# One bias matmul of 33 rows, another order at the joins and in the tail, and other first loads in a graph-attention kernel on 8 cores

**Trace summary.** One profiled execution on the slowest core, in us unless ns is written; L12 is line 12 of the kernel. 1 busy time (PEld: TensorE's weight loads), 2 busy tenths in 40 slices (PEclk: granted clock), 3 DMA queues, 4 the chain that ended last, 5 costly groups with the idle time before them and its releaser, 6 DMA issues.

```text
span 679.3 us, 18813 instructions; the slowest of 8 cores (677.3 to 679.3 us)
## 1 busy us (share of the span) xinstructions
PE 662.2 (97%) x7732; PEld 572.1 (84%) x7732; DVE 537.0 (79%) x1081; ACT 520.9 (77%) x912; POOL 73.7 (11%) x45
## 2 busy tenths in 40 slices
PE   7999999999999999999999999999899999998997
PEld 5666666666999999999998999999899999688754
DVE  6897888888898798798378999854989684689836
ACT  5564668887599989898659898971998879588714
POOL 0126545564000000000000000000000000000000
PEclk8999999999999999999999999999999999999999
DMA  8999998962344233343244445372656694000203
GB/s 247 302 309 331 280 281 268 333 224 94 125 157 110 95 110 93 112 110 100 89 124 140 124 142 145 99 240 57 167 183 215 173 215 152 1 18 25 81 22 124
DMA packets 30362, 105.57 MB, mean 155 GB/s; under 512 B 3381, under 2 KB 3893, under 8 KB 30150
## 3 DMA queue, kind: packets, MB, share of 16 engines
q1 hardware_dynamic: 30278, 104.38, 49.7%
HBM read 85.46 MB, written 18.91 MB: 154 GB/s over the span
## 4 chain that ended last, share of the span: by engine, by line
PE 81%; DVE 8%; ACT 4%; issue 3%; DMA 2%; SPq 0%; DVEq 0%; ACTq 0%
PE acc L699 28%; PE yb L617 14%; PE yb L619 14%; PE yb L618 14%; PE acc L612 2%; ACT m L835 2%; PE xT L612 2%; DVE prod L1133 1%; DVE m L1106 1%; DVE vals L1141 1%; DMA hT<-hT_by_tile 1%; DMA vals<-w_seq 1%; PE acc L682 1%; PE acc L683 1%; PE acc L684 1%
## 5 line engine op out<-in xcount | busy, mean ns | idle before, releaser
L835 ACT ACTIVATE m<-arow,bs 128x512 int8<-128x512 f32 x480 | 301.2, 709 | 7.5 <-DVE bs L1039 5.6
L699 PE MATMUL acc<-vals,m 128*128 128x130 f16 x3968 | 242.8, 220 | 2.9 <-DVE vals L1141 1.9
L699 PEld LDWEIGHTS acc<-vals,m 128*128 128x128 fp8e4 x3968 | 234.5, 98 | 5.3 <-DVE vals L1141 2.4
L617 PE MATMUL yb<-wy,hT 128*128 128x260 f16 (+1 forms) x512 | 133.6, 261 | 1.8 <-DVE bs L1039 1.7
L619 PE MATMUL yb<-wy,hT 128*128 128x260 f16 (+1 forms) x512 | 133.2, 260 | 0.0
L618 PE MATMUL yb<-wy,hT 128*128 128x260 f16 (+1 forms) x512 | 132.9, 260 | 0.0
L617 PE MATMUL yb<-wx,hT 128*128 128x195 f16 (+1 forms) x416 | 115.9, 279 | 3.3 <-DVE wx L1016 1.7
L618 PE MATMUL yb<-wx,hT 128*128 128x195 f16 (+1 forms) x416 | 115.9, 279 | 0.0
L619 PE MATMUL yb<-wx,hT 128*128 128x195 f16 (+1 forms) x416 | 115.8, 278 | 0.0
L854 ACT ACTIVATE vals<-prod 128x520 f16<-128x520 f32 x128 | 75.0, 637 | 35.4 <-DVE prod L1133 24.9
L1141 DVE SCALAR_TENSOR_TENSOR vals<-vals,prod 128x520 f16<-128x520 f16 x128 | 83.4, 694 | 6.6 <-ACT vals L854 6.6
(11 more groups left out here) (192 smaller groups left out, 899.1 us busy)
## 6 DMA issues: line engine op xcount, KB each, us to landing
hT<-hT_by_tile SPq DMA_DIRECT2D x87, 512.0 KB, 4.1
seq_y<-x SPq DMA_DIRECT2D x31, 512.0 KB, 9.5
hT_by_tile<-hT SPq DMA_DIRECT2D x20, 512.0 KB, 7.2
m<-adj SPq DMA_DIRECT2D x12, 512.0 KB, 9.6
arow<-a_by_head SPq DMA_DIRECT2D x16, 256.0 KB, 5.9
wst<-w_out SPq DMA_DIRECT2D x8, 512.0 KB, 6.5
hT_by_tile<-prod SPq DMA_DIRECT2D x6, 512.0 KB, 8.2
hT_by_tile<-hid SPq DMA_DIRECT2D x6, 512.0 KB, 6.8
```

The lines of the kernel that those rows point to most:

```text
L617: pe.matmul(y, left[:, 0, k, :], hi[:, k, c0:c1], start=k == 0, stop=False)
L699: i = pe.matmul(acc[:, it, m * 2 * DC:(m + 1) * 2 * DC], mask[:, j, it * P:(it + 1) * P], vals[:, u % V_SLOTS, j, m, 0:2 * DC], start=b == ...
L835: i = act.activation(m1s[m1_slot(u)][:, j, :].bitcast(I8), arow[:, h % AROW_SLOTS, :], ACT.Sign, bias=bs[:, h, b * BLK + j:b * BLK + j + 1])
```

**Timings so far.**

| | before |
|---|---|
| median of 3 runs | 681.81 us |
| lowest of the 3 | 680.81 us |
| profiled execution, own time | 681.12 us |
| its span (slowest core) | 679.3 us |
| TensorE busy | 662.2 us (97%) |
| VectorE busy | 537.0 us (79%) |
| ScalarE busy | 520.9 us (77%) |
| GpSimd busy | 73.7 us (11%) |

**Task.**

```python
h = relu(layernorm(x))                          # x is [4096, 1024]
seq = (h @ W_seq).reshape(N, 16, 64)            # 16 heads
s1, s2 = einsum(seq, a1), einsum(seq, a2)       # [16, 4096] each
scores = leaky_relu(s1[:, :, None] + s2[:, None, :], 0.2)
attn = softmax(scores + (1 - adj) * -65500, axis=-1)
hidden = einsum('hij,jhd->ihd', attn, seq).reshape(N, 1024)
out = x + elu(hidden @ W_out + b_out)
```

**Patch.**

- The bias row is loaded twice, into partitions 0 and 32 of a tile of 33 rows that GpSimd has zeroed. ScalarE rounds all 33 rows to float16, VectorE replaces row 32 by the low part, and one matmul against 33 rows of ones adds both parts. Before, two matmuls of one row each did it.
- At a join, `differences` is computed ahead of `take_y` and `take_b`; `finish` of a pair of heads comes later; splits of W's low parts and the sums on them come one item later on VectorE.
- In the tail the parts of the output projection of piece 0 go two by two behind three units; unit 54 is compared in three parts and earlier; the first mask of units 55, 56 and 57 is made in an earlier item than the second.
- The last tile's two short pieces are 384 and 128 columns wide instead of 256 and 256.
- First tiles: the second tile of x is loaded in two halves, with W's first piece between them; its first half's statistics are taken ahead of its second half's; the splits of W's parts stand in another order among the first evictions. One square root (scale group 6) moves one item later.

```diff
--- before.py
+++ after.py
...
 DC = DH + 1
-VROW = 136
+VROW, WROW = 136, 264
...
+BIAS_ROWS, LO_ROW = 33, 32
...
-AT_ONCE = 11
+AT_ONCE, ROOT_BEHIND = 11, 6
 SPREAD_IN = {t: q for q, tiles in SPREAD.items() for t in tiles}
 ROOTS, SCALED_LATER = {}, {}
 for i in range(4, len(SCALES)):
     q = SPREAD_IN[SCALES[i][-1]]
-    ROOTS.setdefault(q if i < AT_ONCE else q + 1, []).append(i)
+    ROOTS.setdefault(q if i < AT_ONCE and i != ROOT_BEHIND else q + 1, []).append(i)
...
-PIECES = [(t, 0, D) for t in range(IT - 1)] + [(IT - 1, 0, BANK), (IT - 1, BANK, 3 * BANK // 2), (IT - 1, 3 * BANK // 2, D)]
+OUT_BEHIND = {UNITS - 2 * NB - 1: (0, 1), UNITS - NB - 3: (2, 3), UNITS - NB - 1: (4, 5)}
+PIECES = [(t, 0, D) for t in range(IT - 1)] + [(IT - 1, 0, BANK), (IT - 1, BANK, D - P), (IT - 1, D - P, D)]
 FIRST_COMPARED = {0: range(16, 24), 1: range(18, 26), 2: [28 + j // 2 for j in range(BLK)], 4: (24, 25, 26, 26, 27, 27, 28, 30)}
 FIRST_COMPARED[3] = [T + 2] * BLK
-LATE_COMPARED = {52: 118, 55: 120, 53: 121, 56: 122, 57: 124, 54: 130, 58: 132, 59: 133, 60: 135, 61: 136, 62: 137, 63: 139}
+PARTS_COMPARED = {54: ((126, (7, 0, 1, 2, 3)), (127, (4, 5)), (128, (6,)))}
+LATE_COMPARED = {52: 118, 55: 120, 53: 121, 56: 122, 57: 124, 58: 132, 59: 133, 60: 135, 61: 136, 62: 137, 63: 139}
...
                 compared[n].append((u, j))
+        elif u in PARTS_COMPARED:
+            for n, js in PARTS_COMPARED[u]:
+                compared[n] += [(u, j) for j in js]
...
 ITEMS, AT, COMPARED, MASKED, MADE = plan()
-COMPARE_ORDER = [u for parts in COMPARED for u, j in parts if j == BLK - 1]
+FIRST_J, LAST_J = {}, {}
+for parts in COMPARED:
+    for u, j in parts:
+        FIRST_J.setdefault(u, j)
+        LAST_J[u] = j
+COMPARE_ORDER = [u for parts in COMPARED for u, j in parts if j == LAST_J[u]]
 TAIL = Q
+ONES_AHEAD = {124: 55, 126: 56, 127: 57}
+ONES_ORDER = []
+for n in range(len(ITEMS)):
+    ONES_ORDER += [u for u in MASKED[n] if u not in ONES_AHEAD.values()] + [ONES_AHEAD[m] for m in (n,) if m in ONES_AHEAD]
...
 W_AT |= {3 * T + n: (4, k) for k, n in enumerate((6, 8, 11, 14, 19, 22, 26, 29))}
-WA_AT = {n + 2: c for n, (c, k) in W_AT.items() if k == K - 1 and c < NP}
+WA_AT = {n + 3: c for n, (c, k) in W_AT.items() if k == K - 1 and c < NP}
...
         wx = sb("wx", [P, 2, K, COLS[0]], F16)
-        wy = sb("wy", [P, 2, K, COLS[1]], F16)
+        wy = sb("wy", [P, 2, K, WROW], F16)
...
         a_prod = sb("a_prod", [P, CH[0], DH])
-        ones_row = sb("ones_row", [1, P], F16)
+        ones_row = sb("ones_row", [BIAS_ROWS, P], F16)
...
         r_sb = (hT_f[:, 0:D], hT_f[:, D:2 * D], hT_f[:, 2 * D:3 * D], wy_f[:, 0:D])
-        bias = seq_y3[0:1, 0:D]
-        bias_parts = seq_y3[0:1, D:2 * D].bitcast(F16).rearrange("p (x d) -> p x d", x=2)
+        bias = seq_y3[0:BIAS_ROWS, 0:D]
+        bias_parts = seq_y3[0:BIAS_ROWS, D:3 * D // 2].bitcast(F16)
...
         o_ps = (yb[:, 0:2, :], xT[:, 0:2, :], acc[:, 0:2, :])
-        o_last = (acc[:, 2:3, :], acc[:, 3:4, 0:BANK // 2], yb[:, 0:1, 0:BANK // 2])
+        o_last = (acc[:, 2:3, :], acc[:, 3:4, 0:BANK - P], yb[:, 0:1, 0:P])
...
         w_loaded = [sem(f"w_loaded{n}") for n in range(len(FIRST_KS))]
-        x_begun = sem("x_begun")
+        x_begun, x1_begun = sem("x_begun"), sem("x1_begun")
...
         shares_made, weighted, hid_made = sem("shares_made"), sem("weighted"), sem("hid_made")
-        bias_loaded, bias_hi_made, bias_made = sem("bias_loaded"), sem("bias_hi_made"), sem("bias_made")
+        bias_zeroed, bias_loaded, bias_hi_made, bias_made = sem("bias_zeroed"), sem("bias_loaded"), sem("bias_hi_made"), sem("bias_made")
...
-                    sp.wait_ge(m1_made, UNITS - NB + t + 1)
+                    sp.wait_ge(m1_made, ONES_ORDER.index(UNITS - NB + t) + 1)
...
                 sp.dma_start(x_in[:, 0, D // 2:D], x[0:P, D // 2:D]).then_inc(x_loaded[0], 16)
-                load_x(1)
+                sp.dma_start(x_in[:, 1, 0:D // 2], x[P:2 * P, 0:D // 2]).then_inc(x1_begun, 16)
+                load_w(0)
+                sp.dma_start(x_in[:, 1, D // 2:D], x[P:2 * P, D // 2:D]).then_inc(x_loaded[1], 16)
                 for n, a in enumerate((a1, a2)):
                     sp.dma_start(a_rows[:, n * DH:(n + 1) * DH], a.rearrange("(o d) -> o d", o=1)).then_inc(a_loaded, 16)
-                for n in range(len(FIRST_KS)):
+                for n in range(1, len(FIRST_KS)):
...
                     if n == 3 * T + 4:
-                        sp.wait_ge(prod_made, products_of(1))
-                        sp.dma_start(bias, b_out.rearrange("(a d) -> a d", a=1)).then_inc(bias_loaded, 16)
+                        sp.wait_ge(bias_zeroed, 1)
+                        for row in (0, LO_ROW):
+                            sp.dma_start(bias[row:row + 1, :], b_out.rearrange("(a d) -> a d", a=1)).then_inc(bias_loaded, 16)
...
                 for c in range(1, NP):
+                    if c == NP - 1:
+                        pool.wait_ge(prod_made, products_of(1))
+                        pool.memset(bias, 0.0).then_inc(bias_zeroed, 1)
...
                             pe.wait_ge(ones_row_made, 1)
-                            for x in range(2):
-                                pe.matmul(o, ones_row[:], bias_parts[:, x, cols], start=x == 0, stop=False)
+                            pe.matmul(o, ones_row[:], bias_parts[:, cols], start=True, stop=False)
...
                             pe.wait_ge(b_taken, Q - T)
-                            for k in range(3):
-                                project_out(0, k)
-                        if u == UNITS - NB - 1:
-                            for k in range(3, K - 2):
+                        if u in OUT_BEHIND:
+                            for k in OUT_BEHIND[u]:
...
                     h, b = divmod(u, NB)
-                    if j == 0:
+                    if j == FIRST_J[u]:
...
                                        bias=bs[:, h, b * BLK + j:b * BLK + j + 1])
-                    if j == BLK - 1:
+                    if j == LAST_J[u]:
...
                 norm(0, slice(D // 2, D))
+                split_hi(0, 0)
                 take_hi(0, 0)
-                split_hi(0, 0)
                 take_hi(0, 1)
+                split_hi(0, 1)
                 root(1)
-                split_hi(0, 1)
                 norm(1)
-                split_hi(0, 2)
-                split_hi(0, 3)
-                take_hi(1, 0)
-                split_hi(0, 4)
-                take_hi(1, 1)
-                for k in range(5, K):
+                for k in range(2, 6):
                     split_hi(0, k)
+                for n in range(2):
+                    take_hi(1, n)
+                    split_hi(0, 6 + n)
...
                     if n == 3 * T + 6:
-                        act.wait_ge(bias_loaded, 16)
-                        act.activation(bias_parts[:, 0, :], bias, ACT.Copy, scale=W_SCALE).then_inc(bias_hi_made, 1)
+                        act.wait_ge(bias_loaded, 32)
+                        act.activation(bias_parts, bias, ACT.Copy, scale=W_SCALE).then_inc(bias_hi_made, 1)
...
             def _(dve):
+                def half(t, n):
+                    if t and n == 0:
+                        dve.wait_ge(mv_made, t)
+                    if t < 2 and n == 0:
+                        dve.wait_ge((x_begun, x1_begun)[t], 16)
+                    else:
+                        dve.wait_ge(x_loaded[t % X_SLOTS], 16 * (t // X_SLOTS + 1))
+                    dve.bn_stats(stats[:, n, :], x_in[:, t % X_SLOTS, n * D // 2:(n + 1) * D // 2]).then_inc(stats_made, 1)
+
                 def spread(t, at_once=True):
-                    s = x_in[:, t % X_SLOTS]
-                    if t:
-                        dve.wait_ge(mv_made, t)
                     for n in range(2):
-                        if t == 0 and n == 0:
-                            dve.wait_ge(x_begun, 16)
-                        else:
-                            dve.wait_ge(x_loaded[t % X_SLOTS], 16 * (t // X_SLOTS + 1))
-                        dve.bn_stats(stats[:, n, :], s[:, n * D // 2:(n + 1) * D // 2]).then_inc(stats_made, 1)
+                        if t != 1 or n:
+                            half(t, n)
...
-                def masks(u):
+                def ones(u):
...
                                              ALU.bitwise_xor, ALU.bitwise_and).then_inc(m1_made, 1)
-                    dve.wait_ge(m1_made, u + 1)
+
+                def masks(u):
+                    if u not in ONES_AHEAD.values():
+                        ones(u)
+                    one = m1s[m1_slot(u)].bitcast(U32)
+                    dve.wait_ge(m1_made, ONES_ORDER.index(u) + 1)
...
                 spread(0)
+                half(1, 0)
+                split_lo(0, 0)
+                take_lo(0, 0)
                 spread(1, at_once=False)
-                take_lo(0, 0)
-                split_lo(0, 0)
+                split_lo(0, 1)
                 scales(1)
                 take_lo(0, 1)
```

(29 more changed lines are left out.)

**Forecast.** TensorE, busy 662.2 of 679.3 us, was taken to bound the kernel. Gains of 1.7 + 2.0 + 0.3 + 1.0 = 5.0 us, less some 0.6 us of new waits, from 681.8 us gave 677.4 us, range 673.8 to 681.6 us.

**Effect.**

| | before | after |
|---|---|---|
| median | 681.39 us | 678.05 us |
| profiled execution, own time | 681.12 us | 677.68 us |
| its span, slowest core | 679.3 us | 675.9 us |
| its span, quickest core | 677.3 us | 673.4 us |
| TensorE busy | 662.2 us | 660.7 us |

What follows compares the result with a forecast made beforehand.

Steps and rivals of the forecast that it cites:

- The bias: Bias matmuls: seven pairs of 512 columns and two of 256 become single ones, about 1.7 us off TensorE, all on the path.
- Joins and tail: TensorE's waits for evictions of b (3.3 us), vals (2.4) and sums (1.0): reordered work takes about 2 of these 6.7 us.
- new waits: Waits that the change itself adds: some 0.6 us, subtracted from the 5.0 us of gains.
- Last piece: End of the last tile: with 128 instead of 256 columns, Relu, Exp and the vector step lose about 0.3 us in all.
- The slower case: Last tile's short pieces: the 24 matmuls of 128 columns run no faster than those of 256 did.
- First tiles: Kernel start: W's first piece reaches ScalarE earlier than 9.79 us, while the second tile's 1.7 us still follow; 1.0 us gained.
- The way to slower: x's second tile normalised about 1 us later, join eviction waits 3.3 to 6.6 us, 128-column matmuls no faster: about 684.5 us.

**Why the prediction was right, and where it was not.**

The prediction was 677.4 us, range 673.8 to 681.6 us, and no difference of more than 2%; the kernel measured 678.05 us against 681.39 us, ratio 0.9954 (0.994 to 0.9969). So the time fell by 3.3 us where 4.4 us was forecast, from a median 0.4 us below the 681.8 us that the sum began with. The main cause of the measured gain is that TensorE, busy for 97% of the span, got 1.7 us of bias matmuls less and waited 1.6 us less after the first chunk, and that the last piece ended 0.5 us sooner. Together that is 3.8 us, and the quickest core shows it: its span fell from 677.3 to 673.4 us. The slowest core, which sets the time, won 3.4 us; it is one of those on which TensorE now falls to half clock, and that costs 1.6 us where it happens.

- *The bias: 1.7 us off TensorE, all on the path.* The size holds in the changed kernel: seven pairs of 512 columns lost 0.215 us each, and the two short pieces 0.2 us together. That all of it reaches the end is not general. With the bias alone changed the ratio was 0.9989 (0.9977 to 1.0), about 0.8 us, since the shorter projections in the tail made a wait for the values grow from 1.87 to 2.29 us, and five of eight cores fell to half clock behind it; the quickest core won 1.2 us. That a matmul of 33 rows costs what one of a single row costs agrees with the Trainium skill ("TensorE: Matmul & The Clock Gate", section "Why this matters for your kernels"), which puts a small contraction at the time of a full one.
- *Joins and tail: 2 us of TensorE's 6.7 us of waits.* They fell by 1.6 us. Of the kinds named, the waits for evictions of b went altogether (3.3 us to none on the slowest core); the one at a join was said to persist perhaps, and did not. The mechanism named was right for `finish`, the scaling of a finished pair of heads: with it put back where it was, 1.0 to 1.4 us of eviction wait returned at 483 us. The waits for vals rose by 0.4 us and those for the sums by 1.3 us. The prediction allowed 0.6 us for new waits; they were 1.7 us, and the net came out near by luck, since the removal was larger, too.
- *Last piece: 0.3 us.* It was 0.5 us: 0.34 us from the three instructions at 128 instead of 256 columns and the rest from the shorter last matmul and what follows. The slower case, that matmuls of 128 columns run no faster than those of 256, fell: they start every 0.06 us against 0.11 us. The Trainium skill gives the isolated gap between matmuls as columns over 2.4 GHz plus 2.5 ns, and about 81 ns at 128 columns for a stream in which every matmul has its weight load (the same page, "Back-to-back issue gap"); this kernel is such a stream, and its 0.06 us at 128 and 0.16 us at 384 columns are those of the formula.
- *First tiles: 1.0 us off, as W's first piece comes earlier.* This is the step that failed. That piece came only 0.15 us earlier (9.64 against 9.79 us on the slowest core), and the second tile's normalisation 1.9 us later (13.17 against 11.31 us), which the prediction had named only as a way to slower. The first tile ended 1.2 us later (19.05 against 17.88 us, medians over the cores). What made up for it was not in the sum: from the first tile's eviction to the last of the chunk every core takes 148.6 to 148.7 us instead of 149.9 us, since TensorE's wait of 1.0 us at 33 us for a later tile's normalisation is gone. In the trace it goes with one square root of ScalarE that waited 2.1 us for VectorE in front of an eviction and now comes behind it. The last tile of the chunk ends at 167.7 us instead of 167.8 us, and with the old loads, order and square root all put back the ratio was the same, 0.9954 and 0.9954. So the front is worth nothing as a loss of 1.2 us and a gain of 1.2 us that cancel by luck. The late square root with the old loads was not tried. In TensorE's list of waits the exchange hardly shows: the wait for a normalisation is 1.0 us before and 0.9 us after, but the first is at 33 us and the second at 13 us, for the second tile.
- *The way to slower that was named, with about 684.5 us: a later second tile, join waits twice as long, short matmuls no faster.* It was added up wrongly: 681.8, plus 1.0 for the first tiles, plus 3.3 for the joins, minus 1.7, is 684.4 us without the slower matmuls, and 24 matmuls at 0.11 us in place of 0.06 us are another 1.2 us. Of its three parts the first came, and the others did not.
- *What the sum lacked: the clock.* The late split of W put 1.05 us of VectorE in front of the eviction of a head's sums, the later `finish` had VectorE arrive there late, and TensorE's wait grew from 0.84 to 1.96 us. Behind it, at 382 us, four of eight cores ran for about 3 us at a granted clock of 0.50, 1.2 GHz in place of 2.4 GHz, and took 1.6 us longer over the stretch. With the sums evicted in front of the splits the wait was 1.30 us, no core fell at that place, and the kernel took 679.19 us beside 680.31 us of the changed one on the same chip (ratios 0.995 and 0.997); 0.65 us of these 1.1 us is the wait itself. With the splits an item earlier, as before the change, the idle time was much the same, 2.1 us, but in two waits of 1.3 and 0.8 us: no core fell, and the ratio was 0.9936 (0.9923 to 0.9949). With the splits late and only `finish` put back the wait was 0.9 us, and no core fell either. The Trainium skill says that a monitor sets TensorE's clock by how busy it has been lately ("TensorE: Matmul & The Clock Gate", section "What's actually happening"); what was seen here agrees.

Still open: the same changed kernel gave a ratio of 0.9954 at first and of 0.997 later, and how much of that is the clock and how much are waits for transfers of hT was not separated. The differences ahead of the evictions were not tried by themselves, nor was the order of the output projections in the tail; in the trace its waits are 1.87 and 0.5 us before, and 0.2, 1.3 and 1.3 us after.

**What to carry to other kernels.**

On an engine that is busy for 97% of the span, what is taken off its own work counts in full only where the next wait does not grow: look at what stands behind the shortened stretch. Moving side work of VectorE to another item removes a wait only if no eviction waits behind it there; put it behind the eviction. Two moves that are harmless one by one can meet in front of the same eviction: with either of the two taken back the wait was 0.8 to 1.0 us, with both it was 1.95 us. Compare waits by when they come and not by their sums: a part of a change that is worth nothing can be a loss and a gain of the same size, and the gain may then be had alone. And read the granted clock on every core: a wait of 1.95 us was followed by a loss of another 1.6 us on the cores whose clock fell, where the same idle time in two waits of 1.3 and 0.8 us cost only itself.

**What the hardware showed that was not expected.**

- A single wait of TensorE of about 1.95 us (sums) was followed by a stretch at half clock on 13 of 24 cores, in three profiled executions (four, five and four of eight), and one of 2.29 us (values, in the kernel with the bias alone changed) on five of eight. Behind waits of 1.87 us at 616 us and 1.7 us at 483 us in the kernel before, and of 0.8 to 1.4 us elsewhere, no core fell. In the changed kernel the cores that fell and those that did not had the same wait, to 0.02 us.
- On one chip, the changed kernel had 4.8 cores of eight with a mean granted clock under 0.9985 (38 in 8 executions), with the sums in front 3.0 (15 in 5), and the kernel before 0.9 (10 in 11).
- With the new order of the first tiles 15 of 40 cores ran at half clock for a while between 10 and 20 us (the five profiled executions that have it), with the old order 2 of 24 (three executions). With the old order both of those cores ended their first tile 1.1 to 1.2 us behind the median of their execution, and the last tile of the chunk 1.1 us behind it as well: no later wait took the delay up. With the new order the first tile of the 15 ended at 19.74 us in the median and that of the other 25 at 19.15 us; this compares cores, and no run isolates it.
